# A four-layer gated cross-attention kernel: four more weight tiles in three TensorE passes, other owners for tails and row sums, small loads in another order

### What is the reference?

```python
x = x + tanh(g_xattn[0]) * L0_xattn(layernorm(x), ctx)   # 16 heads of 96, 4 key heads, keys from [ctx, x]
x = x + tanh(g_ffn[0]) * L0_ffn(layernorm(x))            # base + low-rank experts, top 2 of 8
x = x + tanh(g_xattn[1]) * L1_xattn(layernorm(x), ctx)   # linear attention, no weights
x = x + tanh(g_ffn[1]) * L1_ffn(layernorm(x))            # base + bias + Fourier low-rank update
x = x + tanh(g_xattn[2]) * L2_xattn(layernorm(x), ctx, ctx, pos, mask)  # 32 heads of 128, 8 key heads, rotary
x = x + tanh(g_ffn[2]) * L2_ffn(layernorm(x))            # base + bias + experts, top 2 of 8
x = x + tanh(g_xattn[3]) * L3_xattn(layernorm(x), ctx, ctx)             # as L2, causal
x = x + tanh(g_ffn[3]) * L3_ffn(layernorm(x))            # base + bias + experts over a threshold
```

### What was edited?

- The second base (L1 F), the first L3 key tile (L3 K 0) and the second value tiles of L2 and L3 (V 1) are split and multiplied in three fp32r products; the context gets a high and a low part for that.
- L2's and L3's Q 0 and Q 1 tails, and the row sums after the rotation, are dealt anew between VectorE and Pool. Pool computes tails in the stretches between the layers, and no longer has to finish L2's before the norm of the third feed-forward.
- The coefficients and mask of the second feed-forward are loaded after tile 10, the fourth output tile (L0 O 3), instead of before tile 9. x and the constants are issued by ScalarE; the gates, the threshold bias and the positions ride in the constants.

Cut from the diff: declarations, the host's packing of the constants, and where the positions are computed.

```diff
@@ -58,7 +58,7 @@
 ROWS = [item for item in ITEMS if item[1] in "KkQ"]
 ROW = {item: n for n, item in enumerate(ROWS)}
 ROTATED = [item for item in ROWS if item[0] != "L0"]
-SUMMED_ON_VECTOR = [("L2", "Q", 0), ("L2", "Q", 1), ("L3", "K", 1), ("L3", "Q", 0), ("L3", "Q", 1)]
+SUMMED_ON_VECTOR = [("L2", "Q", 1), ("L3", "Q", 1)]
 SUMMED_ON_POOL = [item for item in ROTATED if item not in SUMMED_ON_VECTOR]
 VALUES = [item for item in ITEMS if item[1] in "Vv"]
 PLAIN = [item for item in ROWS if item[0] == "L0"]
@@ -79,7 +79,8 @@
 
 TILES = weight_tiles()
 TILE_AT = {tile: n for n, tile in enumerate(TILES)}
-SPLIT = [tile for tile in TILES if tile[1] in "QO" or tile == ("L3", "F", 0)]
+SPLIT_CONTEXT = [("L3", "K", 0), ("L2", "V", 1), ("L3", "V", 1)]
+SPLIT = [tile for tile in TILES if tile[1] in "QO" or tile in [("L1", "F", 0), ("L3", "F", 0)] + SPLIT_CONTEXT]
 SPLIT_AT = {tile: n for n, tile in enumerate(SPLIT)}
 FF_BASES = ["L0", "L1", "L2", "L3"]
 
@@ -100,7 +101,7 @@
     layer, kind, n = tile
     if kind == "O":
         return tile not in (("L0", "O", 3), ("L2", "O", 6), ("L3", "O", 6))
-    return kind == "Q" and (n == 1 or n == 0 and layer != "L3")
+    return tile in (("L0", "Q", 0), ("L0", "Q", 1), ("L2", "V", 1), ("L3", "Q", 2))
 
 
 V_TAILS = [t for t in SPLIT if tail_on_vector(t)]
@@ -110,8 +111,10 @@
 
 def tails_in_step(L, g):
 
+    if L is L0:
+        return {0: [("L0", "Q", 3), ("L0", "O", 1)], 1: [("L0", "O", 2)], 2: [("L0", "O", 3)], 3: []}[g]
     start = SPLIT_AT[L.name, "O", 0] + 1 + 2 * g
-    end = {"L0": SPLIT_AT["L2", "Q", 0], "L2": SPLIT_AT["L3", "Q", 2] + 1, "L3": len(SPLIT)}[L.name]
+    end = SPLIT_AT["L3", "Q", 2] + 1 if L is L2 else len(SPLIT)
     return SPLIT[start:min(start + 2, end)]
 
 
...
@@ -333,21 +338,16 @@
             first, chunk = inp["L0_K"][0], 4 * 96
             sp.dma_start(ct[:].rearrange("p c t -> p (c t)"), inp["ctx_t"]).then_inc(ct_in, 16)
             sp.dma_start(raw[:, 0, 0:chunk], first[:, 0:chunk]).then_inc(first_in[0], 16)
-            sp.dma_start(x[:], inp["x"]).then_inc(x_in, 16)
             sp.dma_start(raw[:, 0, chunk:2 * chunk], first[:, chunk:2 * chunk]).then_inc(first_in[1], 16)
-            sp.dma_start(consts[:], inp["consts"]).then_inc(consts_in, 16)
             sp.dma_start(raw[:, 0, 2 * chunk:4 * chunk], first[:, 2 * chunk:4 * chunk]).then_inc(raw_in[0], 16)
             tiles(1, 3)
             sp.dma_start(ctx_rows[:], inp["ctx"]).then_inc(rows_in, 16)
             tiles(3, 4)
             tiles(4, 6)
-            sp.dma_start(gates[:], inp["gates"].broadcast_to([P, 8])).then_inc(gates_in, 16)
-            sp.dma_start(bthr[:], inp["b_thr"].broadcast_to([P, 1])).then_inc(gates_in, 16)
-            sp.dma_start(pos_i[:], inp["pos"]).then_inc(pos_in, 16)
             tiles(6, 9)
+            tiles(9, 11)
             sp.dma_start(cf_in[:], inp["F1_coef"]).then_inc(coef_in, 16)
             sp.dma_start(cm_in[:], inp["F1_mask"]).then_inc(coef_in, 16)
-            tiles(9, 11)
             for f in (0, 1):
                 if f == 0:
                     sp.dma_start(FF[0]["ag"][:].rearrange("p c n -> p (c n)"), inp["F0_ag"]).then_inc(small_in[0], 16)
@@ -404,6 +404,17 @@
                 tile = (layer, kind.upper(), n)
                 cols = tile_shape(tile)[1] // C
                 dst = ps[:, bank, 0:cols]
+                if tile in SPLIT_CONTEXT:
+                    w_hi, w_lo = parts_of(tile)
+                    pe.wait_ge(ct_tail, 1)
+                    for c in chunks:
+                        if c % 2 == 0 or c == chunks[0]:
+                            wait_half(tile, c // 2)
+                        mm = triple(pe, dst, ct_hi[:, c], ct_lo[:, c], w_hi[:, c * cols:(c + 1) * cols],
+                                    w_lo[:, c * cols:(c + 1) * cols], c == 0, c == C - 1)
+                    if chunks[-1] == C - 1:
+                        mm.then_inc(projected, 1)
+                    return
                 if kind != "Q":
 
                     k, src = TILE_AT[tile], ct if kind in "KV" else xt
@@ -612,9 +623,19 @@
                 pe.wait_ge(ln_f32, f32_half("F1", 1))
                 pe.wait_ge(small_in[1], 16)
                 for c in range(C):
-                    mm = pe.matmul(ps[0:L1_RANK, EXPERT_BANK, 0:P], enc[:, c], xt[:, c], start=c == 0, stop=c == C - 1)
+                    mm = pe.matmul(ps[0:L1_RANK, GATE_BANK, 0:P], enc[:, c], xt[:, c], start=c == 0, stop=c == C - 1)
                 mm.then_inc(f_t, 1)
-                base(1)
+                w_hi, w_lo = parts_of(("L1", "F", 0))
+                for c in range(C):
+                    if c % 2 == 0:
+                        pe.wait_ge(ln_hi, hi_half("F1", c // 2))
+                        wait_half(("L1", "F", 0), c // 2)
+                    for w in (w_hi, w_lo):
+                        pe.matmul(ps[:, FF_BANK, :], xt_hi[:, c], w[:, c * D:(c + 1) * D], start=c == 0 and w is w_hi, stop=False)
+                pe.wait_ge(ln_lo, HALVED["F1"] + 1)
+                for c in range(C):
+                    mm = pe.matmul(ps[:, FF_BANK, :], xt_lo[:, c], w_hi[:, c * D:(c + 1) * D], start=False, stop=False)
+                mm.then_inc(f_base, 1)
                 pe.wait_ge(f_cols, 2)
                 pe.wait_ge(gk_done, 1)
                 pe.matmul(ps[:, FF_BANK, :], et[:], gk[:], start=False, stop=True).then_inc(f_y, 1)
@@ -742,9 +763,9 @@
             norm_turn("A2")
             into_steps(L2, ("L3", "K", 0))
             steps(L2, ("L3", "K", 1))
-            turn_rows(("L3", "K", 1))
             project(("L3", "V", 0), range(0, 1))
             norm_turn("F2")
+            turn_rows(("L3", "K", 1))
             project(("L3", "V", 0), range(1, 2))
             gate_products(2)
             base_and_experts(2)
@@ -1008,6 +1029,8 @@
                     heads_tail(L, g)
                 if L is L0:
                     rotate(("L2", "K", 0))
+                    v.wait_ge(ct_head, 1)
+                    v.tensor_tensor(ct_lo[:], ct[:], ct_hi[:], ALU.subtract).then_inc(ct_tail, 1)
                     split_tails(owed)
 
             noted(v.memset(gt[:, 7], 0.0))
@@ -1042,13 +1065,11 @@
             top2_gate(0)
             weigh(0)
             columns(("L2", "K", 0))
-            split_tails(1)
             rotate(("L2", "K", 1))
             feed_residual(0)
             norm_stats("A1")
             norm_rows("A1")
             columns(("L2", "K", 1))
-            split_tails(1)
             v.wait_ge(a1_mm, 1)
             link(v.reciprocal(rden[:].rearrange("p c h -> p (c h)"), ps[:, O_BANK, 0:C * L1_HEADS]))
             v.tensor_tensor(attended[:].rearrange("p c (h e) -> p (c h) e", h=L1_HEADS),
@@ -1061,17 +1082,17 @@
                                         op1=ALU.add, accum_out=x_sum[:]))
             norm_rows("F1")
             norm_stats("F1")
+            norm_tail("F1")
             feed_bias(1)
             fourier_halves()
-            split_tails(1)
             norm_scale("F1")
-            split_tails(1)
+            split_tails(2)
             feed_residual(1)
             norm_rows("A2")
             norm_stats("A2")
-            norm_scale("A2")
             norm_tail("A2")
             rotate(("L3", "K", 0))
+            norm_scale("A2")
             rotate(("L2", "Q", 0))
             columns(("L3", "K", 0))
             columns(("L2", "Q", 0))
@@ -1097,6 +1117,7 @@
             norm_tail("A3")
             value_tail(("L3", "V", 0))
             rotate(("L3", "Q", 0))
+            split_tails(1)
             columns(("L3", "Q", 0))
             rotate(("L3", "Q", 1))
             row_max(L3, 0)
@@ -1230,6 +1251,8 @@
                     else:
                         split_heads(max(split - before - between, 0))
 
+            act.dma_start(x[:], inp["x"]).then_inc(x_in, 16)
+            act.dma_start(consts[:], inp["consts"]).then_inc(consts_in, 16)
             norm_head("A0")
             plain(("L0", "K", 0))
             split_heads(2)
@@ -1249,10 +1272,11 @@
             split_heads(2)
             act.wait_ge(consts_in, 16)
             act.copy(ident_r[:], ident).then_inc(ident_done, 1)
-            act.wait_ge(gates_in, 32)
-            act.activation(tg[:], gates[:], ACT.Tanh).then_inc(tanh_done, 1)
-            act.mul(minus_bthr[:], bthr[:], -1.0).then_inc(tanh_done, 1)
+            act.activation(tg[:], gates, ACT.Tanh).then_inc(tanh_done, 1)
+            act.mul(minus_bthr[:], bthr, -1.0).then_inc(tanh_done, 1)
             steps(L0, 1)
+            act.copy(ct_hi[:], ct[:]).then_inc(ct_head, 1)
+            split_heads(4)
             norm_head("F0")
             gate_exps(0)
             split_heads(2)
@@ -1261,13 +1285,13 @@
             act.wait_ge(ln_rstd, NORMS["A1"] + 1)
             act.activation(key_exp[:], xn[:], ACT.Exp, scale=rstd[:]).then_inc(a1_exp, 1)
             value(("L2", "V", 0))
-            split_heads(2)
+            split_heads(3)
             act.wait_ge(projected, ITEM["L1", "G", 0] + 1)
```

(50 more changed lines are left out.)

### Where does the old version spend its time?

One profiled execution on the slowest core, in us unless ns is written; L12 is line 12 of the kernel. 1 busy time (PEld: TensorE's weight loads), 2 busy tenths in 40 slices (PEclk: granted clock), 3 DMA queues, 4 the chain that ended last, 5 costly groups with the idle time before them and its releaser, 6 DMA issues.

```text
span 268.6 us, 3630 instructions; the slowest of 8 cores (266.5 to 268.6 us)
## 1 busy us (share of the span) xinstructions
PE 251.4 (94%) x1225; PEld 185.8 (69%) x1225; DVE 201.2 (75%) x366; ACT 158.4 (59%) x353; POOL 153.6 (57%) x115
## 2 busy tenths in 40 slices
PE   2899997899999989999999999999999999999975
PEld 0478886686636456678888878555767888887754
DVE  0365695885588688698888896697769988889654
ACT  1257784742225330788788887641088888888711
POOL 0005394930220155499999994830047999999440
PEclk9999999999999999999999999999999999999999
DMA  6998999999885389975877765675886685000001
GB/s 151 306 326 274 270 316 346 333 314 314 289 337 178 138 271 270 370 261 243 279 214 293 238 231 165 199 266 189 307 297 226 236 283 187 2 0 0 0 0 42
DMA packets 11378, 60.15 MB, mean 224 GB/s; under 512 B 1664, under 2 KB 3200, under 8 KB 5216
## 3 DMA queue, kind: packets, MB, share of 16 engines
q1 hardware_dynamic: 11312, 59.79, 66.6%
q0 software_dynamic: 48, 0.13, 0.2%
HBM read 59.65 MB, written 0.26 MB: 223 GB/s over the span
## 4 chain that ended last, share of the span: by engine, by line
PE 59%; DVE 15%; DMA 10%; SPq 7%; ACT 3%; issue 3%; POOL 3%; DVEq 0%; ACTq 0%
DMA raw<-in_L_O 10%; PE ps L419 8%; PE ps L537 5%; PE ps L475 5%; PE ps L527 4%; PE ps L528 4%; PE ps L319 4%; PE ps L317 4%; PE ps L318 4%; DVE tails L781 4%; PE ps L560 3%; SPq L331 3%; PE ps L490 3%; PE ps L459 3%; POOL tails L1310 2%
## 5 line engine op out<-in xcount | busy, mean ns | idle before, releaser
L1310 POOL TENSOR_TENSOR tails<-raw,heads 128x512 fp32r<-128x512 f32 (+2 forms) x76 | 113.2, 1514 | 49.7 <-ACT heads L1131 49.5
L1131 ACT CAST heads<-raw 128x1024 fp32r<-128x1024 f32 (+2 forms) x82 | 82.1, 1034 | 5.2 <-DMA raw<-in_L_O 2.9
L781 DVE TENSOR_TENSOR tails<-raw,heads 128x1024 fp32r<-128x1024 f32 (+2 forms) x44 | 63.2, 1442 | 2.4 <-ACT heads L1131 2.4
L1170 ACT ACTIVATE ps<-ps,negmax 128x128 f32<-128x128 f32 (+1 forms) x80 | 28.8, 360 | 27.9 <-DVE negmax L867 27.6
L419 PE MATMUL ps<-raw,ct 128*128 128x512 f32 (+1 forms) x80 | 39.5, 615 | 5.9 <-DMA raw<-in_L_K 5.9
L1328 POOL TENSOR_TENSOR rows<-rows,swapped 128x512 f32<-128x512 f32 x15 | 28.3, 1889 | 18.3 <-DVE swapped L841 18.3
L527 PE MATMUL ps<-heads,ot_hi 128*128 128x512 f32 (+1 forms) x80 | 34.2, 428 | 2.7 <-ACT ot_hi L1190 2.3
L528 PE MATMUL ps<-tails,ot_hi 128*128 128x512 f32 (+1 forms) x80 | 31.4, 393 | 0.0
L890 DVE TENSOR_TENSOR pt_lo<-ps,pt_hi 128x512 fp32r<-128x512 f32 (+1 forms) x28 | 17.0, 614 | 14.9 <-ACT pt_hi L1184 14.4
L419 PEld LDWEIGHTS ps<-raw,ct 128*128 128x128 f32 x80 | 14.7, 203 | 17.7 <-issue 9.7
L1316 POOL TENSOR_TENSOR rstd<-ve,minus_half 128x1 f32<-128x1 f32 x8 | 5.0, 630 | 36.7 <-DVE ve L791 28.6
(11 more groups left out here) (156 smaller groups left out, 435.9 us busy)
## 6 DMA issues: line engine op xcount, KB each, us to landing
raw<-in_L_O SPq DMA_DIRECT2D x20, 1024.0 KB, 6.2
raw<-in_L_Q SPq DMA_DIRECT2D x16, 1024.0 KB, 6.2
raw<-in_L_K SPq DMA_DIRECT2D x4, 1024.0 KB, 14.9
raw<-in_L_F SPq DMA_DIRECT2D x4, 1024.0 KB, 12.4
raw<-in_L_V SPq DMA_DIRECT2D x4, 1024.0 KB, 6.4
raw<-in_L_Q SPq DMA_DIRECT2D x4, 768.0 KB, 13.5
raw<-in_L_V SPq DMA_DIRECT2D x1, 768.0 KB, 11.2
bias<-in_bias SPq DMA_DIRECT2D x1, 768.0 KB, 16.6
```

Of the source, the lines that this page charges most:

```text
L781: v.tensor_tensor(tails[0:parts, k, cols], raw[0:parts, k, cols], heads[0:parts, s % HEADS, cols], ALU.subtract).then_inc(w_tail_v, 1)
L1131: act.copy(heads[0:parts, s % HEADS, cols], raw[0:parts, k % RING, cols]).then_inc(w_head, 1)
L1170: e = act.activation(sc, sc, ACT.Exp, bias=negmax[:, G % 2, h:h + 1], accum_out=sums[:, G % 2, h:h + 1])
L1310: gp.tensor_tensor(tails[0:parts, k, piece], raw[0:parts, k, piece], heads[0:parts, s % HEADS, piece], ALU.subtract).then_inc(w_tail_p, 1)
```

### What were the times without the change?

| | |
|---|---|
| time, median of 3 runs | 270.15 us (269.71 to 271.65) |
| the profiled execution's own time | 270.36 us |
| its span, slowest core (core 0) | 268.6 us (cores 266.5 to 268.6) |
| granted TensorE clock, core 0 | 1.000 |
| busy PE / PEld / DVE | 251.4 / 185.8 / 201.2 us |
| busy ACT / POOL | 158.4 / 153.6 us |
| DMA | 60.15 MB, 224 GB/s over the span |

### What happened to the run time?

The kernel now needs 4.5% more time.

The changed kernel takes 282.56 us (median of 4 runs, 281.86 to 283.61) against 270.12 us for the kernel before, a ratio of 1.0446 with a 95% interval of 1.0405 to 1.0486: 12.4 us slower. The profiled execution has a span of 281.0 us on core 0 (277.0 to 281.0 on the eight). In some executions, of any of these kernels, the cores of a die run some per cent longer at a lower granted clock; times and ratios here leave those executions out, and each ratio is against the kernel before as it was run along with it.

What follows compares the result with a forecast made beforehand. TensorE was taken to set the pace. Gains of 2.3 (base and value tiles), 0.4 (key), 1.0 (loads), 0.5 (issue slots) and 0.4 (third norm) sum to 4.6 us, giving 265.5; predicted 265.8 us, range 262.6 to 269.6.

Steps and rivals of the forecast that it cites:

- strongest way to the other side: Pool or ScalarE late with new halves ahead of second base, key or value tiles: about 277 us; slower 0.08.
- The third gate: Pool's 5.65 us of tails ahead of the third feed-forward norm leave the chain; 0.4 us counted.
- The three-pass base: The second base (L1 F), split instead of plain f32, takes 0.90 us off TensorE.
- The value tiles: Two second value tiles (L2 and L3), split instead of plain f32, give 2 x 0.71 us on TensorE.
- the key tile: The L3 key fills gaps while VectorE and ScalarE prepare norms; 0.4 of its 0.7 to 0.9 us counts.
- The L3 query sum: Pool sums instead of VectorE ones, listed among the added work without a size.
- The load order: Coefficients and mask behind the fourth output tile bring it 1.5 us sooner, 1.0 counted; freed issue slots perhaps 0.5.
- Its 0.5 us: Issue slots freed at the start of the kernel, worth perhaps 0.5 us.

### Why was the prediction wrong?

**The main cause.** The change gave Pool the tails of two more tiles around the first feed-forward's gate and two halves at the third's. While Pool subtracted 128 x 512 pieces, VectorE's gate operations of 128 x 64 took 1.04 to 1.31 us instead of 0.22; the norm's rstd (reciprocal standard deviation), also Pool's, came 2.5 us later after the residual than before. The gate product came 11.38 us after the attention's residual instead of 5.41, and TensorE sat idle for 5.1 us. Its granted clock then fell from 1.00 to 0.50, from 2.4 to 1.2 GHz, for about ten microseconds, and the two stages behind the gate took 4.3 us more than before (2.8 to 4.3 on the eight cores). In the same way the third gate lost 2.6 us. With Pool's four half tiles at the first gate shortened to 16 of every 512 columns, and everything else kept, the ratio to the kernel before fell from 1.0446 to 1.0095; with the work kept whole and only held back until each gate was done, to 1.0018 (0.9973 to 1.0063). Six such Pool operations added to the kernel before made it 3.0% slower by themselves.

The Trainium skill says in "SBUF — State Buffer", section "Who interferes with whom", that a VectorE instruction with two SBUF inputs contends with a GpSimd instruction that reads SBUF, and that the port pair they share is an exclusive lock; of VectorE's two-port modes it says that whoever issues first has the pair for the whole instruction, while the other blocks. With that the trace agrees: the slow operations of the gate are those with two SBUF inputs, and they end with Pool's pieces, while the row maximum of 8 logits, with one input, took 0.16 us in the midst of them, as before.

**The step that failed.** The sum of the forecast had no term for what Pool's new tails do to the gate; it put that at nothing. It took Pool as an engine off the path, which could hurt only by being late with a half tile: its strongest way to the other side was tails late ahead of the base, the key or the value tiles, and slower had a chance of 0.08. What stood at nothing measured 5.97 us up to the first gate product, 4.3 us in the two stages behind it and 2.6 us at the third gate. TensorE never waited for a tail in the stretch that lost most. The forecast missed that the gate is a chain of short dependent VectorE operations which TensorE waits for, that Pool's tails lengthen those of them with two inputs in SBUF, and that rstd stands in Pool's queue. The kernel before had Pool idle there: it had 3.74 busy us of 20 from 60 to 80 us. That idle time was what kept the gate short: six spare Pool operations in it lengthened the kernel before's gate stage from 5.41 to 9.47 us. Its own trace even showed such a price elsewhere. The operation that scales the rotation table by rstd, 128x256 with one tensor input, took 1.38 us beside Pool's tails, which ran from 96.45 to 99.04 us, and 0.35 us where Pool was idle:

```profile
96.52 1.38 DVE L809 TENSOR_SCALAR rope_q<-ropeL,rstd 128x256 f32<-128x256 f32 x1 [0.66 <-POOL rstd L1316]
185.81 0.35 DVE L809 TENSOR_SCALAR rope_q<-ropeL,rstd 128x256 f32<-128x256 f32 x1 [0.67 <-POOL rstd L1316]
```

**The third gate.** The forecast counted 0.4 us won there, since Pool's 5.65 us of tails left the chain ahead of the norm. The norm was indeed freed, but new tails stood behind it, in the gate: the stage went from 6.28 to 8.87 us, and the term had the wrong sign. With those tails shortened as well the stage took 6.16 us, so that freeing the norm was worth 0.1 us by itself.

**The second feed-forward.** The three-pass base was forecast at 0.90 us less. In the change itself its stage took 9.17 us instead of 8.59, because VectorE computed two half tiles' tails (3.44 us, slowed by Pool from some 1.2 each) ahead of the residual. With those moved behind it, the L3 query sum back on VectorE and Pool's tails at both gates cut to 16 columns, the stage took 7.73 us: the base brought 0.86 us where nothing else was in the way, with most of its own tails on Pool left out.

**The value tiles.** The forecast of 1.4 us for two looks too high. In that same kernel the stages around them are shorter than before by 0.38 and 0.28 us for L2 and 0.23 and 0.10 us for L3, 1.0 us in all and with other effects in it. What the key tile brought of its forecast 0.4 us is not shown apart.

**The L3 query sum.** It was named among the additions and not priced. On Pool it took 2.2 us and TensorE waited 1.0 us for it; with the sum back on VectorE, and four tiles' Pool tails cut short in both kernels compared, L3's first row maximum came 1.2 us sooner in its stage (11.19 us instead of 12.36).

**The load order.** The coefficients behind the fourth output tile, with the freed issue slots, were forecast at 1.5 us. On core 0 the first attention ended 2.28 us sooner, and 40 to 60 us gained 2.4 busy us of TensorE. But that end varies by 3 us over the cores of one execution: in the mean of the eight it came 1.5 us sooner, and in the three kernels with shortened tails, which have the same loads, 0.6 to 1.0 us sooner than in the kernel before with spare Pool work, which has the old ones. So the forecast had the mechanism, and these runs do not fault its total. Its 0.5 us were in the wrong place, since the start itself gained nothing: TensorE's first matmul moved from 4.53 to 7.54 us, with its wait for the first key tile grown from 5.9 to 7.5 us (6.2 to 7.8 on the eight cores).

So most of the promised microseconds were there: the kernel with VectorE's tails and the sum set back and most of four tiles' tails taken off Pool took 266.14 us, beside the 265.8 of the forecast. That nearness is partly luck, as the kernel before, run along with it, took 274.0 us and not 270.1. The forecast was the time of a kernel in which Pool's new work costs nothing, and it was this that was not so.

### What carries over to other kernels?

Before filling an idle stretch of Pool, look at what VectorE does there: if it is a chain of short operations on SBUF that TensorE waits for, each of them can grow to the length of one Pool piece (here from 0.22 to about 1.2 us). Put such bulk work beside long matmul stretches, behind a wait on the last operation of the chain; the order alone was worth some 4% here. And price a stall of TensorE with the clock that follows it: behind 5.1 us of idling, matmuls at half pace cost 2.8 to 4.3 us more. Compare all cores before a difference of a microsecond or two is put down to a change.

### What was not expected of the hardware?

The granted clock did not follow the length of the gap alone, nor did the kernel decide it. In the changed kernel all eight cores idle 5.1 us at the first gate, and all fall to 0.50. At the norm of the third attention all eight idle 1.4 us; cores 0, 6 and 7 then fall to 0.50, and the other five stay at 1.00, in the same execution. TensorE on core 0:

```profile
102.00:104.00 2.00, 0.57 (x5) 1.00 0.95 344
104.00:106.00 2.00, 1.71 (x7) 0.75 1.02 279
106.00:108.00 2.00, 2.00 (x6) 0.50 0.99 332
```

And on core 3, which leaves that gap 2.2 us earlier:

```profile
100.00:102.00 2.00, 0.57 (x5) 1.00 0.78 324
102.00:104.00 2.00, 1.71 (x9) 1.00 0.96 250
104.00:106.00 2.00, 2.00 (x11) 1.00 0.91 273
```

The stage up to the first row maximum takes 13.7 us on the cores that fell and 12.1 on the others. At the third gate all eight idle 2.5 us; cores 2, 3 and 4 fall and need 4.1 us for the next stage, the others 2.5. The kernel before does the same at its last norm, where all eight idle 1.4 us: its last stage takes 7.4 us on cores 0, 2, 4 and 7, and 8.7 us on the other four. Core 0, then core 1, which leaves the gap 3.1 us earlier:

```profile
258.00:260.00 2.00, 0.66 (x4) 1.00 0.00 0
260.00:262.00 2.00, 1.77 (x15) 1.00 0.00 0
```

```profile
256.00:258.00 2.00, 1.53 (x10) 0.92 0.00 0
258.00:260.00 2.00, 2.00 (x11) 0.50 0.04 8
```

So a short gap costs 1.3 to 1.7 us on one core and nothing on the next, with the same program and in the same execution. The Trainium skill, in "TensorE: Matmul & The Clock Gate", section "What's actually happening", describes a monitor of recent activity that does not start its count with the kernel; that the same gap falls differently on cores which reach it at other times agrees with this, and no run here isolates it.
